# Decoding half of a 16-entry weight table on TensorE with comparison planes, in a two-layer transformer block

**Profiler page.** How to read it: one execution, slowest core, us unless ns; L and a number is a source line. 1 busy time by engine, 2 the same in 40 slices (tenths; PEclk the granted TensorE clock), 3 DMA queues, 4 the chain that set the end, 5 groups by cost and what they waited for, 6 DMA issues and landing times.

```text
span 224.7 us, 4643 instructions; the slowest of 8 cores (220.4 to 224.7 us)
## 1 busy us (share of the span) xinstructions
PE 196.3 (87%) x1742; PEld 169.2 (75%) x1742; DVE 162.1 (72%) x314; ACT 132.0 (59%) x222; POOL 97.2 (43%) x98
## 2 busy tenths in 40 slices
PE   2494399798999999984999999799999999999994
PEld 1483387494588887874999888588987988887993
DVE  1589999799999981859469969686477783434483
ACT  0799967879995377731836766028463425667230
POOL 5107032400332253168357688949654212844230
PEclk9999569799999999999699999999999999999999
DMA  3860476202653103998110565000655000000011
GB/s 98 240 215 0 70 217 103 36 6 36 107 84 61 47 3 72 301 342 240 51 50 0 81 108 83 13 7 0 101 88 95 3 0 3 3 3 0 0 50 47
DMA packets 10037, 17.21 MB, mean 77 GB/s; under 512 B 2528, under 2 KB 3936, under 8 KB 10016
## 3 DMA queue, kind: packets, MB, share of 16 engines
q1 hardware_dynamic: 9856, 16.56, 32.0%
q0 software_dynamic: 160, 0.36, 0.8%
HBM read 10.03 MB, written 0.52 MB: 47 GB/s over the span
## 4 chain that ended last, share of the span: by engine, by line
PE 49%; DVE 16%; issue 3%; SPq 2%; DMA 2%; ACT 0%; DVEq 0%
PE gu L538 6%; PE gu L539 5%; PE gu L540 5%; DVE values L849 4%; PE acc L538 3%; PE acc L539 3%; PE acc L540 3%; PE pv L655 3%; DVE mx L953 2%; SPq L485 2%; DMA stk<-split 2%; DVE xn L907 2%; PE paira L629 2%; PE pairb L629 2%; PE pairb L538 2%
## 5 line engine op out<-in xcount | busy, mean ns | idle before, releaser
L1031 POOL TENSOR_TENSOR hs<-hb,hs 128x256 fp32r<-128x256 f32 (+1 forms) x18 | 15.4, 861 | 55.5 <-ACT hs L825 55.5
L849 DVE COPY_PREDICATED values<-bits,values 128x1024 f32<-128x1024 uint16 (+1 forms) x28 | 38.1, 1392 | 1.7 <-ACT values L746 1.3
L538 PE MATMUL gu<-xT,wG 128*128 128x256 f32 x112 | 32.8, 292 | 0.4 <-DVE hb L991 0.3
L539 PE MATMUL gu<-xT,wG 128*128 128x256 f32 x112 | 31.6, 282 | 0.0
L540 PE MATMUL gu<-xT,wG 128*128 128x256 f32 x112 | 31.5, 281 | 0.0
L825 ACT CAST hs<-hb 128x256 fp32r<-128x256 f32 (+1 forms) x40 | 16.1, 408 | 18.3 <-POOL hb L1059 11.0
L1059 POOL TENSOR_TENSOR hb<-hb,combB 128x256 f32<-128x256 f32 x22 | 17.1, 780 | 20.9 <-DVE hb L991 15.9
L984 DVE SCALAR_TENSOR_TENSOR th<-th,gu 128x256 f32<-128x256 f32 (+1 forms) x40 | 16.6, 416 | 11.6 <-ACT th L816 11.5
L816 ACT ACTIVATE th<-gu 128x256 f32<-128x256 f32 (+1 forms) x40 | 15.4, 386 | 14.1 <-PE gu L540 14.1
L538 PEld LDWEIGHTS gu<-xT,wG 128*128 128x128 f32 x112 | 21.1, 189 | 1.9 <-DVE hb L991 0.9
L539 PEld LDWEIGHTS gu<-xT,wG 128*128 128x128 f32 x112 | 21.1, 188 | 0.0
(11 more groups left out here) (205 smaller groups left out, 577.1 us busy)
## 6 DMA issues: line engine op xcount, KB each, us to landing
stk<-split SPq DMA_DIRECT2D x96, 64.0 KB, 2.4
rawG<-w_lin SPq DMA_DIRECT2D x7, 512.0 KB, 10.1
rawA<-w_lin SPq DMA_DIRECT2D x8, 256.0 KB, 10.0
rawQ<-w_lin SPq DMA_DIRECT2D x1, 776.0 KB, 7.3
idx<-idx SPq DMA_DIRECT2D x3, 256.0 KB, 7.5
rawB<-w_lin SPq DMA_DIRECT2D x1, 768.0 KB, 8.3
xt<-x_in SPq DMA_DIRECT2D x2, 256.0 KB, 5.3
y_out<-xt SPq DMA_DIRECT2D x2, 256.0 KB, 2.4
```

The lines of the kernel that those rows point to most:

```text
L538: pe.matmul(out, lhs(0), rhs(0), start=start, stop=False, **more)
L539: pe.matmul(out, lhs(0), rhs(1), start=False, stop=False, **more)
L849: dve.copy_predicated(value_of(r, kept), bit_of(r, bit), value_of(r, other)).then_inc(select_done, 1)
```

**Timings so far.**

| | us |
|---|---|
| time, median of 3 runs | 225.16 (224.85 to 227.45) |
| the profiled execution's own time | 226.4 |
| its span on the slowest core (core 0) | 224.7 |
| spans of the 8 cores | 220.4 to 224.7 |
| TensorE busy | 196.3 (87%) |
| VectorE busy | 162.1 (72%) |
| ScalarE busy | 132.0 (59%) |
| GpSimd busy | 97.2 (43%) |

**Computes.**

```python
def _ghost_linear(x, idx, lut):
    w = lut[idx]                                     # lut: 16 values
    return jnp.einsum('bsh,oh->bso', x, w)
gate = _ghost_linear(x, gate_idx, lut)               # 688 x 256 indices
up = _ghost_linear(x, up_idx, lut)                   # 688 x 256
h = jax.nn.silu(gate) * up
return _ghost_linear(h, down_idx, lut)               # 256 x 688
...
x = x + attn0(xn) + ghost_ffn(xn)                    # layer 0; x: 2 sequences x 256 x 256 on a core
xn = _layernorm(x, axis=-1)
x = x + attn1(xn) + moe_ffn(xn)                      # layer 1: 8 experts and a shared part
```

**Change tried.** Of the 4,288 table columns, 2,240 leave the select path and are decoded in five units (`DECODED`): all of the down weights and the last two gate-up tiles. For these, the host lays each index out on 4 partition groups of 32 (`quad0`; 16-bit, so four times the columns), GpSimd subtracts the group's number 0 to 3 (`SHIFT`), VectorE compares the result with 0, 4, 8 and 12 (`PLANE`, 16-bit in and out), and TensorE multiplies the four planes by a small table holding the 16 values in three 16-bit pieces (`DC`: 48 matmuls of 32 output rows for a unit). ScalarE and VectorE split the sum in PSUM into its two parts. The first weights are loaded in two pieces (`qk0`, `v0`), indices and inputs in another order, and all five engines' orders are new; 9 `WARM` steps of 8 products are left of 14.

```diff
 N_QKVR = KT * (3 * D + NE)
 T0_LAST = INTER - (T0 - 1) * P
-DN_COL, GU_HALF = N_GU0, 2 * GU_TILE
-CHUNKS = ((("A", 0, GU_HALF),), (("C", 0, 4 * D),), (("A", GU_HALF, GU_HALF),),
-          (("A", 2 * GU_HALF, N_GU0 - 2 * GU_HALF), ("C", 4 * D, 2 * D)))
-WIDTH = [sum(w for _, _, w in parts) for parts in CHUNKS]
-IDX_AT = [sum(WIDTH[:c]) for c in range(len(CHUNKS))]
+CHUNKS = (("A", 0, 2 * GU_TILE), ("A", 2 * GU_TILE, 2 * GU_TILE))
+CHUNK_MAX = 2 * GU_TILE
 N_CHUNKS = len(CHUNKS)
-CHUNK_OF_G, CHUNK_OF_D = (0, 0, 2, 2, 3, 3), (1, 1, 1, 1, 3, 3)
-CHUNK_MAX = max(WIDTH)
+
+QUADS = LUT // 4
+PIECES_OF_VALUE = 3
+DECODED = (("C", 0, 2 * D), ("C", 2 * D, 2 * D), ("A", 4 * GU_TILE, GU_TILE),
+           ("A", 5 * GU_TILE, N_GU0 - 5 * GU_TILE), ("C", 4 * D, 2 * D))
+N_DECODED = len(DECODED)
+DECODED_G, DECODED_D = {4: 2, 5: 3}, (0, 0, 1, 1, 4, 4)
+SHIFT_BY = ("pool", "pool", "pool", "pool", "pool")
+DEC_MAX = 2 * D
+QUAD_AT = [4 * sum(w for _, _, w in DECODED[:u]) for u in range(N_DECODED)]
 BITS = 4
 PAIRS = LUT // 2
 SELECTS = ((0, 1, 1), (2, 3, 1), (4, 5, 1), (0, 2, 2), (6, 7, 1), (4, 6, 2), (0, 4, 3))
...
-PIECES = [("qkv0", "act", "dve"), ("wo0", "act", "dve"), ("qkv1", "act", "dve"),
+PIECES = [("qk0", "act", "dve"), ("v0", "act", "dve"), ("wo0", "act", "dve"), ("qkv1", "act", "dve"),
...
-        LOAD:qkv0 LOAD:wo0 STK:0:0 LOAD:qkv1 STK:0:1 STK:0:2 STK:0:3 NM:0 STK:1:0 STK:1:1 STK:1:2 STK:1:3 LOAD:wo1
-        NM:1 LOAD:gu1_0 LOAD:gu1_1 LOAD:gu1_2 LOAD:gu1_3 LOAD:gu1_4 LOAD:gu1_5 LOAD:gu1_6 LOAD:dn1_0 LOAD:dn1_1
-        LOAD:dn1_2 LOAD:dn1_3 LOAD:dn1_4 LOAD:dn1_5 LOAD:dn1_6 STK:2:0 STK:2:1 STK:2:2 STK:2:3 NM:2 STK:3:0 STK:3:1
-        STK:3:2 STK:3:3 NM:3 OUT:2 OUT:3
+        QUAD:0 LUT TABLE IDX:0 XL:0 XL:1 LOAD:qk0 IDENT QUAD:1 QUAD:2 MASKS LOAD:v0 QUAD:3 ROPE IDX:1 STK:0:0 QUAD:4
+        STK:0:1 STK:0:2 STK:0:3 NM:0 LOAD:wo0 LOAD:qkv1 LOAD:gu1_0 STK:1:0 LOAD:gu1_4 LOAD:gu1_6 LOAD:gu1_2 STK:1:1
+        STK:1:2 LOAD:gu1_1 STK:1:3 LOAD:dn1_0 LOAD:dn1_2 LOAD:dn1_1 LOAD:dn1_3 LOAD:gu1_5 NM:1 LOAD:gu1_3 LOAD:dn1_5
+        LOAD:dn1_4 STK:2:0 STK:2:1 STK:2:2 LOAD:wo1 STK:2:3 NM:2 LOAD:dn1_6 STK:3:0 STK:3:1 STK:3:2 STK:3:3 NM:3
+        OUT:2 OUT:3
     "pe": """
-        WARM:4 X:0 WARM:0 WARM:3 WARM:13 WARM:11 V:0 QK:0 X:1 WARM:6 WARM:8 WARM:7 WARM:5 MAX:0:0 MXM:0:0 WARM:10
-        MAX:0:1 MXM:0:1 MAX:0:2 WARM:2 MAX:0:3 MXM:0:2 MXM:0:3 G:0:0 MAX:0:4 MXM:0:4 WARM:12 MAX:0:5 MXM:0:5 MAX:0:6
-        MXM:0:6 MAX:0:7 MXM:0:7 WARM:9 WARM:1 NM:0 QK:1 G:0:1 ST:0:0 STM:0:0 ST:0:1 STM:0:1 ST:0:2 STM:0:2 ST:0:3
...
+        WARM:0 WARM:12 X:0 DC:0 QK:0 WARM:1 V:0 DC:1 DC:2 MAX:0:0 MXM:0:0 WARM:2 MAX:0:1 MXM:0:1 WARM:5 X:1 G:0:0
+        MAX:0:2 MXM:0:2 WARM:6 MAX:0:3 MXM:0:3 MAX:0:4 MXM:0:4 G:0:1 MAX:0:5 WARM:3 MXM:0:5 MAX:0:6 MXM:0:6 MAX:0:7
+        MXM:0:7 DC:3 WARM:7 NM:0 D:0:0 QK:1 DC:4 ST:0:0 STM:0:0 ST:0:1 STM:0:1 G:0:2 G:0:3 PV:0:0 ST:0:2 ST:0:3
+        STM:0:2 STM:0:3 G:1:0 G:1:1 ST:0:4 MAX:1:0 STM:0:4 MXM:1:0 D:0:1 PV:0:1 ST:0:5 ST:0:6 STM:0:5 STM:0:6 G:1:2
...
+        STM:1:5 PV:1:1 ST:1:6 ST:1:7 STM:1:6 PV:1:2 STM:1:7 PROJ:0 PV:1:3 TR:1 G:1:5 OT:1 X:2 WARM:13 PROJ:1 QK:2
...
     "act": """
-        VALUE:0:0 VALUE:0:1 X:0 HI:qkv0 VALUE:0:2 VALUE:0:3 VALUE:0:4 VALUE:0:5 VALUE:0:6 VALUE:0:7 QK:0 VALUE:1:0
-        VALUE:1:1 VALUE:1:2 VALUE:1:3 V:0 VALUE:1:4 VALUE:1:5 VALUE:1:6 HI:wo0 X:1 VALUE:1:7 WHI:0 VALUE:2:0
-        VALUE:2:1 VALUE:2:2 VALUE:2:3 WHI:1 VALUE:2:4 VALUE:2:5 VALUE:2:6 NM:0 VALUE:2:7 VALUE:3:0 G:0:0 QK:1
...
+        VALUE:0:0 VALUE:0:1 VALUE:0:2 VALUE:0:3 HI:qk0 VALUE:0:4 VALUE:0:5 X:0 VALUE:0:6 DC:0 HI:v0 VALUE:0:7 QK:0
+        VALUE:1:0 V:0 VALUE:1:1 VALUE:1:2 DC:1 DC:2 WHI:0 VALUE:1:3 VALUE:1:4 X:1 VALUE:1:5 VALUE:1:6 G:0:0
+        VALUE:1:7 H:0:0 DC:3 NM:0 G:0:1 QK:1 WHI:1 DC:4 ST:0:0 G:0:2 ST:0:1 H:0:1 HI:qkv1 H:0:2 PV:0:0 G:0:3 ST:0:2
+        ST:0:3 G:1:0 ST:0:4 HI:gu1_4 ST:0:5 PV:0:1 ST:0:6 G:1:1 ST:0:7 H:0:3 H:1:0 G:1:2 PV:0:2 HI:gu1_0 G:1:3 H:1:1
...
     "dve": """
-        LNS:0 BIT:0:0 DIFF BIT:0:1 BIT:0:2 LNN:0 SELECT:0:0 BIT:0:3 X:0 LO:qkv0 BIT:1:0 SELECT:0:1 LNS:1 SELECT:0:2
-        SELECT:0:3 SELECT:0:4 QK:0 SELECT:0:5 SELECT:0:6 BIT:1:1 BIT:1:2 LNN:1 SELECT:1:0 SELECT:1:1 SELECT:1:2
-        BIT:1:3 SELECT:1:3 BIT:2:0 SELECT:1:4 X:1 MAX:0:0 MAX:0:1 SELECT:1:5 MAX:0:2 MAX:0:3 SELECT:1:6 MAX:0:4
-        MAX:0:5 MAX:0:6 MAX:0:7 BIT:2:1 BIT:2:2 BIT:2:3 BIT:3:0 SELECT:2:0 SELECT:2:1 SELECT:2:2 QK:1 SELECT:2:3
...
+        DIFF TABLE BIT:0:0 BIT:0:1 BIT:0:2 LNS:0 LNS:1 SELECT:0:0 PLANE:0:0 PLANE:0:1 PLANE:0:2 PLANE:0:3 LNN:0
+        SELECT:0:1 SELECT:0:2 X:0 LO:qk0 SELECT:0:3 PLANE:1:0 PLANE:1:1 PLANE:1:2 PLANE:1:3 DC:0 LO:v0 SELECT:0:4
+        BIT:0:3 QK:0 BIT:1:0 SELECT:0:5 PLANE:2:0 PLANE:2:1 PLANE:2:2 PLANE:2:3 LNN:1 SELECT:0:6 DC:1 BIT:1:1
+        BIT:1:2 PLANE:3:0 DC:2 MAX:0:0 MAX:0:1 SELECT:1:0 SELECT:1:1 X:1 PLANE:3:1 PLANE:3:2 MAX:0:2 G:0:0 MAX:0:3
+        MAX:0:4 PLANE:3:3 SELECT:1:2 MAX:0:5 MAX:0:6 SELECT:1:3 MAX:0:7 SELECT:1:4 DC:3 PLANE:4:0 SELECT:1:5 BIT:1:3
+        PLANE:4:1 PLANE:4:2 SELECT:1:6 PLANE:4:3 QK:1 DC:4 G:0:1 G:0:2 G:0:3 LO:qkv1 MAX:1:0 G:1:0 MAX:1:1 G:1:1
...
     "pool": """
-        LNS:0 LNS:1 WLO:0 WLO:1 H:0:0 WLO:2 H:0:1 H:0:2 H:0:3 H:1:0 H:1:1 WLO:3 H:1:2 H:1:3 H:0:4 H:0:5 LO:gu1_1
...
+        SHIFT:0 LNS:0 SHIFT:1 SHIFT:2 LNS:1 SHIFT:3 WLO:0 H:0:0 SHIFT:4 WLO:1 H:0:1 H:0:2 H:0:3 H:1:0 H:1:1 H:1:2
...
+                elif name == "qkv1":
+                    sp.wait_ge(plane_done, QUADS * N_DECODED)
...
+                elif kind == "QUAD":
+                    if r >= 2:
+                        shift_done(sp, r - 2)
+                    width = 4 * DECODED[r][2]
+                    sp.dma_start(quads[:, r % 2, 0:width], quad0[:, QUAD_AT[r]:QUAD_AT[r] + width])\
+                        .then_inc(quad_loaded[r], 16)
...
+                elif kind == "DC":
+
+                    banks_free(pe, s)
+                    if r == 0:
+                        pe.wait_ge(table_step, 2 * PIECES_OF_VALUE)
+                    width = DECODED[r][2]
+                    for v in range(QUADS):
+                        pe.wait_ge(plane_done, QUADS * r + v + 1)
+                        for n in range(PIECES_OF_VALUE):
+                            for g in range(4):
+                                mm = pe.matmul(banks(s)[32 * g:32 * g + 32, 0, 0:width], table[:, n, v, :],
+                                               plane[:, v, g, 0:width], start=v == n == 0,
+                                               stop=v == QUADS - 1 and n == PIECES_OF_VALUE - 1, skip_group_check=True)
+                        if v < QUADS - 1:
+                            mm.then_inc(plane_read, 1)
+                    mm.then_inc(unit_ready, 1)
...
-                    if r < B:
-                        chunk_ready(pe, CHUNK_OF_G[j])
+                    if r < B and j in DECODED_G:
+                        decoded(pe, DECODED_G[j])
+                    elif r < B:
+                        chunk_ready(pe, j // 2)
...
-                        chunk_ready(pe, CHUNK_OF_D[j])
+                        decoded(pe, DECODED_D[j])
...
                     act.wait_ge(select_done, len(SELECTS) * (r + 1))
-                    for w, value in chunk_parts(r, 0):
-                        last = act.copy(w, value)
-                    last.then_inc(chunk_hi, 1)
+                    act.copy(chunk_w(r, 0), value_of(r, 0)).then_inc(chunk_hi, 1)
...
+                elif kind == "DC":
+                    unit_filled(act, s)
+                    act.copy(decoded_w(r, 0), banks(s)[:, 0, 0:DECODED[r][2]]).then_inc(decoded_hi, 1)
...
+                elif kind == "TABLE":
+
+                    dve.wait_ge(quad_table_loaded, 32)
+                    dve.tensor_copy(quad_piece[:, 0, :], quad[:, 0:QUADS]).then_inc(table_step, 1)
+                    for n in range(1, PIECES_OF_VALUE):
+                        dve.wait_ge(table_step, 2 * n - 1)
+                        dve.tensor_tensor(quad_rest[:, n - 1, :], quad[:, 0:QUADS] if n == 1 else quad_rest[:, n - 2, :],
+                                          quad_piece[:, n - 1, :], ALU.subtract).then_inc(table_step, 1)
+                        dve.wait_ge(table_step, 2 * n)
+                        dve.tensor_copy(quad_piece[:, n, :], quad_rest[:, n - 1, :]).then_inc(table_step, 1)
+                    dve.wait_ge(table_step, 2 * PIECES_OF_VALUE - 1)
+                    dve.tensor_tensor(table[:, :, :, :].rearrange("p n v m -> p (n v) m"),
+                                      quad_piece[:, :, :].rearrange("p n v -> p (n v)").unsqueeze(2)
+                                      .broadcast_to([P, PIECES_OF_VALUE * QUADS, 32]),
+                                      eye[:, :].unsqueeze(1).broadcast_to([P, PIECES_OF_VALUE * QUADS, 32]), ALU.mult)\
+                        .then_inc(table_step, 1)
+                elif kind == "PLANE":
+
+                    shift_done(dve, r)
+                    if r and j == QUADS - 1:
```

(118 more changed lines are left out.)

123 lines of the change are left out of this document (53 added, 70 removed).

**Outcome.** The kernel now needs 13.9% more time.

| | before | after |
|---|---|---|
| time, median of 4 runs, us | 225.64 (224.85 to 227.45) | 259.11 (255.89 to 260.46) |
| ratio, 95% interval | | 1.139 (1.130 to 1.147) |
| the profiled execution's own time, us | 226.4 | 258.68 |
| its span on the slowest core, us | 224.7 | 256.4 (core 1; cores 248.3 to 256.4) |
| TensorE busy + idle, us | 196.3 + 28.4 | 209.2 + 47.2 |

A forecast was written before the change was run, and what follows sets the result against it. VectorE was taken to bound the kernel up to about 110 us, TensorE after. TensorE's 196 + 13 - 5 = 204 us, with some 16 of 28 idle us remaining, gave 220 us, range 213 to 231.

The forecast's parts named there:

- VectorE is full up to 110 us and TensorE waits for it; behind that TensorE is full: Whole span: VectorE, decoding the table, sets the time until about 110 us, then TensorE; TensorE is idle 28 us.
- VectorE saves 3 to 7 us net: VectorE: 14 selects (about 19 us) and 8 bit planes (3.4) go; planes, splits (some 3) and small table (1 to 2) come.
- the planes: VectorE: 17.5 comparison planes' worth of 2,048 columns are added, at 0.6 to 0.85 us, 11 to 15 us.
- ScalarE was not last: ScalarE sheds half of its values and was not last; no time was given for it.
- TensorE comes to 204 us: TensorE's work: 196 us, plus 13 for decoding products, less 5 for forty warm products fewer.
- The decoding products: TensorE: about 53 sets of four 32-column products side by side, 0.2 to 0.3 us each, 13 us in all.
- The decoding fills waits, 16 of 28 idle us remain: TensorE: decoding fills waits of 10 to 50 us, a gate-up tile the one near 100; some 16 idle us remain.
- the gate-up tile put ahead of the second layer's first transposes: Near 100 us, where TensorE stands 3.41 us: the last gate-up tile, moved ahead, fills that wait.
- The other side: Ahead of second q and k VectorE gains some 11 us, attention starts later: 230 us; slower by over 2% had chance 0.25.

The follow-up runs named there:

- All cuts together: Changed kernel, shifts on ScalarE, layer 1 routing later, one of three table pieces, one of four plane groups, first input first: 243.1 us (241.4 to 251.7).

**Why the prediction was wrong.**

The forecast was 220 us, 213 to 231; measured were 259.1, against 225.6 before. Main cause, shown in both directions: GpSimd's five shifts of the index planes, 24.9 us of work on an engine that seemed to have room, hold up VectorE instructions that are issued during them. With the shifts on ScalarE the kernel took 243.0 us, 16 less; with no shift at all 246.0; and five such shifts in the kernel before, their results unused, made it 243.3 in place of 226.1 (one execution). So the shifts cost 13 to 17 of the 33 us. The steps of the forecast in turn; the second and the fifth failed, and the sixth, the forecast's own rival, came true beside them.

1. **VectorE is full up to 110 us and TensorE waits for it; behind that TensorE is full.** Held. In layer 1 TensorE is busy 111.6 of 119.0 us, before 112.5 of 118.3.

2. **VectorE saves 3 to 7 us net.** The terms were right: 14 selects went, the planes took 11.6 us (11 to 15 forecast). With no shift on any engine VectorE is busy 158.1 us against 162.1, a saving of 4. The step that failed is a term put at nothing without a reason: GpSimd's part of the change was not priced at all, and it is VectorE that pays for it: 172.7 us, 10.6 more than before. The difference is instructions that were stretched: a cast of 4 columns 5.25 us for 0.17, two normalisations 5.88 for 0.74, a split 3.91 for 0.72, a select 2.95 for 1.3, two normalisations 1.32 for 0.74. The excess is 5.1 + 5.1 + 3.2 + 1.65 + 0.6 = 15.7 us, and VectorE's busy time falls by 172.7 - 157.5 = 15.2 when ScalarE shifts. Row maxima read from PSUM ran inside a shift at their usual 0.42 and 0.68 us. The Trainium skill's page "SBUF — State Buffer", section "Who interferes with whom", states that VectorE and GpSimd share one pair of ports as an exclusive lock: the one that issues first keeps it for its whole instruction, a cast or a tensor_scalar of VectorE can want it, a tensor_tensor with both inputs in SBUF needs part of it, and a reduction never does. By that rule the cast, the normalisation and the split can be stopped and the maxima not; the trace agrees, 5.25, 5.88 and 3.91 us beside 0.42, except that the split ends 1.2 us before the shift's recorded end.

   The trace of the kernel before already showed the coupling, from the other side. A GpSimd addition on 128 x 2, 0.22 us at its first use, took 3.53 us beside three selects of VectorE and ended with them:

```profile
17.14 3.76 DVE L849 COPY_PREDICATED values<-bits,values 128x1024 f32<-128x1024 uint16 x3
...
17.42 3.53 POOL L1036 TENSOR_SCALAR vareps<-mv 128x2 f32<-128x2 f32 x1 [10.90 <-DVE mv L901]
```

3. **ScalarE was not last.** Held: 114.4 us busy, 132.0 before, 122 with the shifts on it, and the kernel then gains.

4. **TensorE comes to 204 us.** Nearly: 209.2, and 206.6 without shifts. The decoding products took 15.8 us for the 13 forecast. With two thirds of them left out and the shifts on ScalarE, TensorE is busy 5.3 us less, idle 4.9 us more, and the time does not move; its granted clock in the first 60 us was lower then, 0.91 to 0.94 for 0.97 to 1.00.

5. **The decoding fills waits, 16 of 28 idle us remain.** This is the other step that failed. Idle time rose to 47.2 us, and without shifts to 37.4 (244.0 - 206.6). TensorE's early waits are not for work of any kind but for what VectorE delivers next in its fixed order: the first transposes start at 28.0 us for 8.8 before, and the longest wait there is 24.6 us for the normalised input. Nor did the gate-up tile put ahead of the second layer's first transposes fill the wait there: it is 3.3 us, before 3.0.

6. **The other side: VectorE gets some 11 us more ahead of the second sequence's q and k, attention starts later, 230 us.** Named, and real. With the shifts on ScalarE VectorE is busy 50.0 us ahead of that split for 40.8 before (all 20 planes, all 14 selects; before, 17 of 28), and the split comes at 59.7 us for 50.7: 9.1 us more work, 9.0 us later. That core ends 11.5 us later than the slowest before. It was taken as the less likely case, though the orders show it: the selects removed were mostly those behind the second q and k, the planes added all lie ahead of them. So even without the shifts the change lost. Its 230 us was too low by the shifts, and by what follows.

Without any shift the kernel's slowest core ends at 244.0 us, 19.3 behind the slowest before. By milestones these are 10.7 us up to the second q and k, 2.2 up to the first transposes of layer 1, and 6.4 in layer 1, which the forecast left unchanged. That last part goes with a new wait: TensorE's routing step waits for VectorE's combination weights, which it did not before. On the two cores where this wait was 2.9 us, layer 1 took 122.4 and 124.8 us at a mean granted clock of 0.96 and 0.93; on the six where it was 0.6 to 0.7, it took 116.8 to 117.4 at 0.98 to 0.99; before, 117.4 to 119.1 on all eight. The trace shows the main cause over again in the long wait, with no shift involved. VectorE's last four products for these weights, of 128 x 8 each, take 0.64 us together in the kernel before, where GpSimd does nothing meanwhile. In the new orders a GpSimd product (`hs`) and, right behind it, a split of weights (`wG`) fall on them. On the slowest core the third of the four lasts 0.76 us, until `hs` ends, and the fourth 2.38, until `wG` ends. On core 0 the third gets through in 0.22 us, the fourth ends with `hs`, and `wG` comes too late to hold any. The slowest core, and in the last line the four products on core 0:

```profile
138.64 3.34 DVE L1034 SCALAR_TENSOR_TENSOR comb<-ex,rsum,sel 128x8 f32<-128x8 f32 x4
138.93 0.73 POOL L1128 TENSOR_TENSOR hs<-hb,hs 128x256 fp32r<-128x256 f32 x1 [3.06 <-ACT hs L888]
139.61 2.34 POOL L1122 TENSOR_TENSOR wG<-rawG,wG 128x1024 fp32r<-128x1024 f32 x1
...
137.62 1.12 DVE L1034 SCALAR_TENSOR_TENSOR comb<-ex,rsum,sel 128x8 f32<-128x8 f32 x4
```

Every core of the kernel as changed and of this one shows one of the two: 3.3 us and a wait of 2.9, or 1.1 us and a wait of 0.6 to 0.7. No run moved these GpSimd instructions away from the weights, so what it costs in time is not shown apart. The stages of the slowest core show what follows the wait (length; busy us of PE, PEld, DVE, ACT, POOL; clock, DMA share, GB/s):

```profile
140.00:145.00 5.00, 2.87 (x11) 2.26 (x12) 3.24 (x4) 0.37 (x1) 1.96 (x1) 0.61 0.63 102
145.00:150.00 5.00, 5.00 (x27) 4.21 (x26) 2.24 (x7) 1.66 (x3) 2.15 (x4) 0.50 0.67 137
150.00:155.00 5.00, 5.00 (x29) 4.37 (x28) 3.27 (x8) 1.76 (x4) 2.33 (x3) 0.52 0.33 62
```

TensorE is idle for 2.1 of 5 us, and then works without a pause from 145 to 155 us at 1.2 GHz, the lower of its two levels: 53 products, where core 0 of the same run does 86. It is no fixed price: in the kernel as changed, the three cores with the 2.9 us wait took 119.0, 120.2 and 123.0 us. Moving TensorE's routing step behind two down products did not cure it: the four products still took 3.4 us on three cores, the wait fell to 1.5 us at most, a new one of 1.0 us came up on every core, and layer 1 took 117.9 to 122.6 us.

What stays open is how to get the 10.7 us back. VectorE's comparisons are a part: with three quarters of them left out the kernel is some 3 us faster by medians, for 6.4 us less work. Loading the first input earlier gave nothing. Putting the first q and k ahead of the decoding lost some 2%, but in an order that also brought a block of indices late, for which VectorE stood 4.1 us. All cuts together brought the second q and k to 57 to 60 us, not to 51. Moving the second q and k themselves ahead of the last selects and planes was not tried.

**What to carry to other kernels.**

Price a helper operation on GpSimd by what it holds up on VectorE, not by GpSimd's free time: look for VectorE instructions that are suddenly as long as the GpSimd instruction beside them, and try the helper on ScalarE or fold it into an operand. A new order of steps can lay an old GpSimd instruction over a small VectorE one in the same way, so look again behind the part that was changed. Work taken off a busy engine counts only where it lay ahead of the next step that another engine waits for; count, in the fixed order, what stands ahead of that step before and after. A wait of TensorE is filled by new work only if that work does not come through the engine that is waited for.

**What the runs showed of the hardware.**

- Smallness does not protect a VectorE instruction: a cast of 128 x 4, issued 0.2 us after a GpSimd instruction of 5.44, took 5.25 us and ended with it; a product of 128 x 8 took 2.38 us beside a GpSimd split of 2.34 and ended with it, where it took 0.22 with nothing beside it.
- The same shift of 2,048 16-bit columns took 5.44 us on GpSimd and 2.0 on ScalarE, and with it on ScalarE VectorE's cast, normalisations and split were back at 0.17, 0.74 and 0.72 us.
- Conditional copies are held too: on all eight cores the select issued 2.8 us into the last shift took 2.95 us in place of 1.3 and ended 0.6 us before the shift's recorded end. Selects that began just before a shift, or in its last 1.3 us, kept to 1.3.
- Twelve sets of four 32-column products (one unit of 512 columns) took 2.77 us at a granted clock of 1.00, 0.23 us a set.
